# An FFN interleaved with a recurrent scan: gate/up matmuls placed by equal sums per stage, a down product counted as five

## What was changed

The old list puts the work in one line, six gate/up parts and then one down product that counts as four, and cuts the line at 64 equal marks; a down product lies where it begins. The new list places the 44 down products evenly over the 64 stages first, and then gives each stage as many gate/up parts as bring its running sum to an equal share, with a down product counted as five parts. A period of 16 stages (which repeats four times in a block) had these counts of gate/up parts, with + where a down product lies too:

```diff
-DOWN_COST = 4
+DOWN_COST = 5
...
-        group = 2 * GU_PARTS + DOWN_COST
-
-        def stage(at):
-            return FFN_FIRST + at * STAGES // (group * len(downs))
+        parts = GU_PARTS * len(gate_ups)
+        room = (parts + DOWN_COST * len(downs)) / STAGES
+
+        def down_stage(n):
+            return FFN_FIRST + n * STAGES // len(downs)
+
+        downs_at = [0] * STAGES
+        for n in range(len(downs)):
+            downs_at[down_stage(n) % STAGES] += 1
+        part_stage = []
+        for k in range(STAGES):
+            s = FFN_FIRST + k
+            free = room * (k + 1) - DOWN_COST * sum(downs_at[x % STAGES] for x in range(FFN_FIRST, s + 1))
+            part_stage += [s] * (min(parts, round(free)) - len(part_stage))
+        assert len(part_stage) == parts
 
         def gate_up_stage(n, part):
-            return stage(n // 2 * group + n % 2 * GU_PARTS + part)
-
-        def down_stage(n):
-            return stage(n * group + 2 * GU_PARTS)
+            return part_stage[n * GU_PARTS + part]
```

## The computation

```python
def _derivative(q, p, drive, coupling, bias):
    dq = q - q ** 3 / 3.0 - p + drive + jnp.tanh(q) @ coupling.T + bias
    dp = EPSILON * (q + ALPHA - BETA * p)
    return (dq, dp)
...
(_, _), q_trace_tbn = jax.lax.scan(scan_fn, (q0, p0), drive_tbn)   # 256 steps, 4 derivatives each
...
gate_up = jnp.einsum('bsh,oh->bso', x, w_gu)          # w_gu, w_down from FP4 and scales
gate, up = (gate_up[..., :I], gate_up[..., I:])       # I = 1408, H = 512
y = jnp.einsum('bsi,hi->bsh', jax.nn.silu(gate) * up, w_down)
return y / jnp.sqrt(jnp.mean(y * y, axis=-1, keepdims=True) + EPS)
...
x = x + ffn(scan(...))
```

## The kernel as it stood

| | before |
|---|---|
| median of three runs | 1477.7 us (1476.33 to 1479.62) |
| the profiled execution: its own time, its span | 1477.39 us, 1475.4 us |
| TensorE busy (matmuls) | 1376.2 us, 93% |
| VectorE busy | 1393.8 us, 94% |
| ScalarE busy | 763.1 us, 52% |
| L634 scan matmuls, x32768 | 1000.5 us |
| L356 gate/up, 16 bits, x4224 in three groups | 286.3 + 222.9 + 128.5 us |
| L367 down, 32 bits, x1408 | 309.3 us |

### Profiler output for the unedited kernel

How to read it: one execution, slowest core, us unless ns; L and a number is a source line. 1 busy time by engine, 2 the same in 40 slices (tenths; PEclk the granted TensorE clock), 3 DMA queues, 4 the chain that set the end, 5 groups by cost and what they waited for, 6 DMA issues and landing times. The chain is left out here.

```text
span 1475.4 us, 94031 instructions
## 1 busy us (share of the span) xinstructions
PE 1376.2 (93%) x38433; PEld 1266.5 (86%) x38433; DVE 1393.8 (94%) x10250; ACT 763.1 (52%) x5886; POOL 50.7 (3%) x89
## 2 busy tenths in 40 slices
PE   2567999999999999999999999999999999999998
PEld 0356899999999999989999999999999999998998
DVE  6999999999999999999999999999999999999991
ACT  4444555555555555555555555555555555555551
POOL 0441000000000000000000000000000000000000
PEclk9999999999999999999999999999999999999999
DMA  9200000010000000000000000001000000000000
GB/s 228 48 7 3 15 8 8 4 26 5 22 8 4 26 4 26 5 22 8 4 26 4 26 4 22 8 4 26 4 26 4 22 8 4 26 4 26 4 22 23
DMA packets 11955, 28.61 MB, mean 19 GB/s; under 512 B 1537, under 2 KB 5889, under 8 KB 11393
## 3 DMA queue, kind: packets, MB, share of 16 engines
q1 hardware_dynamic: 11520, 22.57, 6.0%
q10 hardware_dynamic: 2, 0.03, 0.0%
HBM read 18.40 MB, written 4.19 MB: 15 GB/s over the span
## 5 line engine op out<-in xcount | busy, mean ns | idle before, releaser
L634 PE MATMUL scan_ps<-th,wscan 128*128 128x32 f16 x32768 | 1000.5, 177 | 58.0 <-ACT th L674 35.7
L634 PEld LDWEIGHTS scan_ps<-th,wscan 128*128 128x128 f16 x32768 | 912.4, 96 | 153.6 <-ACT th L674 116.6
L674 ACT ACTIVATE th<-scan_ps 128x16 f16<-128x16 f32 x1536 | 275.1, 184 | 488.1 <-DVE scan_ps L780 488.1
L720 DVE TENSOR_TENSOR th<-t,th 128x16 f16<-128x16 f32 x2048 | 351.1, 174 | 31.3 <-ACT t L676 5.4
L367 PE MATMUL y_ps<-wffn,shared 128*128 128x128 f32 x1408 | 309.3, 303 | 0.0
L356 PE MATMUL gu_ps<-shared,raw 128*128 128x128 f16 x1408 | 286.3, 218 | 0.0
L676 ACT ACTIVATE t<-scan_ps 128x16 f32<-128x16 f32 x1536 | 268.6, 180 | 0.0
L356 PE MATMUL gu_ps<-shared,hi_early 128*128 128x128 f16 x1792 | 222.9, 218 | 0.2 <-DVE shared L383 0.2
L367 PEld LDWEIGHTS y_ps<-wffn,shared 128*128 128x128 f32 x1408 | 210.7, 190 | 0.0
L674 ACT ACTIVATE th<-q_raw 128x16 f16<-128x16 f32 x512 | 106.2, 207 | 170.1 <-DVE q_raw L780 161.3
L446 ACT ACTIVATE sum_r<-dr,constant 128x64 f32<-128x64 f32 x528 | 184.7, 352 | 17.5 <-DMA dr<-drive 17.5
(11 more groups left out here) (51 smaller groups left out, 1017.0 us busy)
## 6 DMA issues: line engine op xcount, KB each, us to landing
raw<-packed SPq DMA_DIRECT2D x11, 768.0 KB, 10.3
dr<-drive SPq DMA_DIRECT2D x34, 128.0 KB, 3.2
shared<-x SPq DMA_DIRECT2D x16, 256.0 KB, 3.7
out<-shared SPq DMA_DIRECT2D x16, 256.0 KB, 2.9
coup<-coupling_t SPq DMA_DIRECT2D x1, 1024.0 KB, 12.9
shared<-scales ACTq DMA_DIRECT2D x1, 33.0 KB
q_raw<-cond_t SPq DMA_DIRECT2D x1, 16.0 KB, 5.4
bias<-bias_t SPq DMA_DIRECT2D x1, 2.0 KB, 6.9
```

Of the source, the lines that this page charges most:

```text
L634: i = nc.tensor.matmul(to, wscan[:, w, part, kt, cols], moving, start=first, stop=last, skip_group_check=True)
L674: nc.scalar.activation(th[s % 2][:, c, 0, :], q, ACT.Tanh, scale=1.0 / S).then_inc(now.tanh_hi, 1)
L720: nc.vector.tensor_tensor(th[s % 2][:, c, 1, :], t32[:, c, :], th[s % 2][:, c, 0, :], ALU.subtract).then_inc(now.tanh_lo, 1)
```

## Expected

Each steady stage was taken to last the slower of the lap and TensorE's sum; with all overhang gone, 60 periods x 0.20 us give 12 us, 11 of them taken, so 1466.7 us, between 1461 and 1474.

## On the chip

The edit saved 0.93% of the run time.

| | before | after |
|---|---|---|
| median | 1477.2 us (1476.33 to 1479.62, 4 runs) | 1464.8 us (1464.08 to 1465.72, 4 runs) |
| ratio to before | | 0.9907 (0.9895 to 0.9919) |
| span of the profiled execution | 1475.4 us | 1463.7 us |
| TensorE busy, VectorE busy | 1376.2, 1393.8 us | 1384.4, 1387.3 us |

A forecast was written before the change was run, and what follows sets the result against it.

The forecast's parts named there:

- TensorE's prices: TensorE in the stage from 709.33: scan 0.84 us, gate/up part 0.055 us, down product 0.28 us, 1.45 us with six parts.
- The lap, read from four stages in a row without overhang: Steady blocks, stages from 704.03 to 709.33: 5.30 us, 1.325 us each, 21.20 us for sixteen; sets every stage after the change.
- The sum: Fifteen FFN blocks of four periods: 60 x 0.20 = 12 us of overhang goes, of which 11 us were taken.
- one needless deduction: Of the 12 us gain only 11 were taken, since a stage after an overhang now makes up a little.
- the shifted SiLU, products and stores: In a few stages of the steady blocks these shift, none into a wait; VectorE, ScalarE and TensorE keep the same work.
- A down product is worth five parts: TensorE's FFN work: a down product costs 0.28 / 0.055 = 5 gate/up parts, the ratio the change takes.
- The risk that was named: 240 groups of four stages slow from 5.35 to 5.46 us, losing 26 us, 1504 us in all; slower given 0.05.

## Looking back

### Why the prediction was right

The main cause of the gain is the overhang: the time by which TensorE's work in a stage passes the lap, the round of scan matmuls, reductions and tanh that a stage needs anyway. It is 11.4 us of the 12.75 us that the blocks with an FFN gained in the traces. Before, some stages had five or six gate/up matmuls and a down product behind their scan matmuls, and TensorE needed 1.37 to 1.45 us for them, where a stage otherwise takes about 1.33 us. With the new placement none does, and a period of sixteen stages takes 21.21 us instead of 21.40. With the new placement and a down product counted as ten, which puts eleven gate/up matmuls into some stages, the kernel took 1490.8 us; with it counted as four, which puts at most seven there, it took 1464.3 us, against 1464.8 us for the change and 1477.2 us before. The time follows the fullest stages.

- **TensorE's prices: right.** I had read 0.84 us for a stage's scan, 0.055 us for a gate/up matmul and 0.28 us for a down product from the one stage of 1.45 us whose next scan followed at once. They held: a stage with eleven matmuls took 0.82 + 11 x 0.055 = 1.43 us, as measured.
- **The lap, read from four stages in a row without overhang: right.** 5.30 us for four, 21.20 us for sixteen were forecast; 5.30 and 21.21 us came. Taking a third of the gate/up matmuls out altogether left sixteen stages at 21.21 us, so the lap and not TensorE's sum sets them now. The forecast held TensorE's sum against a mean lap of 1.325 us; the laps of the four kinds of stage go from 1.29 to 1.36 us, and in the shortest kind the fullest stage needs 0.82 + 8 x 0.055 = 1.26 us. It held for every kind, with about 0.03 us to spare.
- **The sum: right, with one needless deduction and one wait that it left out.** 60 periods of sixteen stages at 0.20 us gave 12 us, from which 1 us was taken off because a stage after an overhang makes up a little (1.28 us after the one of 1.45). The 21.40 us of the old period had that making-up in it already. In the traces the fifteen blocks gained 12.75 us. The overhang is 11.4 us of it: 60 x 0.19 us from the one period, and 11.4 us as well when the median time of each of a block's 64 stages is summed over the run. The rest comes from single stages. In the kernel before there are three, from 660.16, 1004.37 and 1347.79 us, which took 2.15, 2.04 and 2.12 us where the same stage of a block usually takes 1.34 us, 2.3 us too much together. In each of them VectorE waited, at the last step of a block, until GpSimd had cleared the semaphores of the block before (L893), for 2.0 us in all, and TensorE waited behind it; why the clearing was late there is not known. With the old placement and a down product counted as five this wait comes twice (1.4 us), in the four kernels with the new placement never. Against it stands one stage of 1.89 us after (from 1332.69 us, usually 1.35). The prediction had said that the shifted SiLU, products and stores fall into no wait; it did not see that one might go. One execution of each kernel was traced, so it is not shown that the placement takes the wait away. That 12.4 us lies so near the plain 12 us is in part luck: the overhang was a little less, and the wait came on top.
- **A down product is worth five parts: right as a price, and not what brought the gain.** With the old placement and a five in place of the four the kernel was slower than before by 3.3 us (ratio 1.0022, 1.0012 to 1.0032), and with the new placement four did as well as five.
- **The risk that was named, that an idler TensorE falls to the pace of the first block (5.46 us for four stages, 1504 us in all): it did not come.** With a third of the gate/up matmuls gone TensorE waited 11.1 us for the tanh in 90 us (1.2 us with the change), and the pace stayed at 5.30 us.

The first of the three waits for GpSimd, in VectorE's timeline of the kernel before (in brackets the idle time ahead of the instruction, and what ended it):

```profile
660.78 0.29 DVE L714 SCALAR_TENSOR_TENSOR with_p<-p_state,sum_r 128x128 f32<-128x128 f32 x1 [0.72 <-POOLq L893]
```

What the lap is made of can be read in the timeline of the kernel after over all engines, one stage from reduction to reduction (start us, length us, engine):

```profile
702.92 0.22 DVE L788 TENSOR_REDUCE scan_ps<-scan_ps 128x16 f32<-128x48 f32 x1
...
703.17 0.18 ACT L682 ACTIVATE th<-scan_ps 128x16 f16<-128x16 f32 x1 [0.68 <-DVE scan_ps L788]
...
703.41 0.97 PE L642 MATMUL scan_ps<-th,wscan 128*128 128x32 f16 x32
...
703.46 0.38 DVE L728 TENSOR_TENSOR th<-t,th 128x16 f16<-128x16 f32 x2
...
703.76 0.19 DVE L749 SCALAR_TENSOR_TENSOR q_cub<-q_sq,scan_ps 128x32 f32<-128x32 f32 x1
...
703.98 0.20 DVE L754 SCALAR_TENSOR_TENSOR scan_ps<-with_q,q_cub 128x32 f32<-128x32 f32 x1
...
704.22 0.21 DVE L788 TENSOR_REDUCE q_raw<-scan_ps 128x16 f32<-128x48 f32 x1
```

From 702.92 to 704.22 the work goes from VectorE to ScalarE and back to VectorE, with TensorE's scan beside it, and behind the scan TensorE's FFN work has room until the next tanh. Which of the links between 703.46 and 704.22 is the last one was not tried. Nor does any run tell whether the lap is the latency of this chain or simply VectorE's own work: VectorE reads busy for 20.88 of 21.21 us with the change, and for 20.87 with a third of the gate/up matmuls gone.

TensorE's busy time could have misled here. It read 21.21 of 21.21 us, and with a third of the gate/up matmuls gone still for 21.06: a matmul is drawn for 0.22 us and the next one starts 0.055 us later, so the drawn times cover gaps of more than 0.1 us. The weight loads fell from 19.55 to 18.32 us in the same sixteen stages and showed the cut better. The Trainium skill, in "Perfetto Trace Analysis", section "Identifying the Most-Contended Engine", says that matmul busy time is not a good measure of how near the engine is to its limit, since pipelined matmuls look smaller in the trace, and that the share of weight loading is one of the two to use. This case's trace agrees that the first misleads, with 99% for it (21.06 / 21.21) and 86% for the other (18.32 / 21.21) in the kernel with fewer matmuls; but here the drawn matmuls look larger than they are, not smaller.

### What to carry to other kernels

Where filler work is laid behind the steps of a chain, price it by the distance between starts in a step that is full, price the chain by several steps in a row that are not, and ask only whether any step's sum passes the lap of its own kind of step: here levels of seven or eight matmuls under the lap cost the same, and eleven cost 26.0 us. An exact ratio between two kinds of filler was worth nothing while all steps stayed below the lap, and where the pieces were laid down in clumps it did not help. A step after a late one gave back part of the delay, so a sum of overhangs step by step came out too high (34.5 us summed for the stages with eleven, 26.0 us measured), and a period measured with overhang already has that in it. A period is not the whole run either: single stages outside its pattern held 2.3 us, and only the stages of the whole run, laid side by side, show them.

### What was not expected of the hardware

The slower pace of the first block was not the pace of the later blocks. In TensorE's timeline of the kernel after, where the FFN begins, the same gate/up matmuls first start 0.105 us apart (161.05 to 161.26 for two) and last 0.31 us, and in the next stage start 0.055 us apart (162.57 to 162.68) and last 0.22 us; the scan's 32 matmuls go from 1.03 to 0.99 us with it:

```profile
161.05 0.42 PE L364 MATMUL gu_ps<-shared,hi_early 128*128 128x128 f16 x2
161.26 0.31 PE L364 MATMUL gu_ps<-shared,raw 128*128 128x128 f16 x1
...
161.69 1.03 PE L642 MATMUL scan_ps<-th,wscan 128*128 128x32 f16 x32
162.57 0.27 PE L364 MATMUL gu_ps<-shared,hi_early 128*128 128x128 f16 x2
162.68 0.22 PE L364 MATMUL gu_ps<-shared,raw 128*128 128x128 f16 x1
163.07 0.99 PE L642 MATMUL scan_ps<-th,wscan 128*128 128x32 f16 x32 [0.17 <-ACT th L682]
```

The row of granted clock over the slow stretch reads 1.00 all the same (the last three columns are clock, DMA share and GB/s). It is no measurement there: the trace's first record of the clock begins at about 162.3 us, where the spacing changes, and the view counts a time without a record as 1.00.

```profile
156.80:161.70 4.90, 4.75 (x121) 3.96 (x118) 4.66 (x35) 2.47 (x22) 0.00 (x0) 1.00 0.02 5
```

So the first block runs at the slow level too: its scans last 1.03 to 1.05 us where nearly all later ones last 0.97 to 1.00 us, which is about the size of the 0.04 us by which each of its stages is longer (5.46 against 5.30 us for four). That the one makes the other was not tried. Its 5.46 us are no measure of how an idle TensorE paces the later blocks, though I had feared that they were. The Trainium skill, in "TensorE: Matmul & The Clock Gate", section "Wait — 56ns, not 53.3ns?", gives 106.7 ns between starts of 128 columns at 1.2 GHz and 55.6 ns at 2.4 GHz. Both spacings of the trace agree with it, 0.105 and 0.055 us; the granted clock in the profile's row, 1.00, does not tell them apart here.
